# The attention front of a layer, normalised, turned and projected chunk by chunk

**Profile.** The page is one execution under the profiler, slowest core; times in us unless marked ns, Lnnn a source line. Parts: engine busy times, 40 slices in busy tenths (PEclk is TensorE's granted clock), DMA queues, the critical chain, the costliest instruction groups (busy, mean ns, idle before and its releaser), DMA issues.

```text
span 2930.4 us, 104281 instructions
## 1 busy us (share of the span) xinstructions
PE 2819.1 (96%) x26996; PEld 1117.2 (38%) x26997; DVE 2515.6 (86%) x2520; ACT 2405.8 (82%) x4690; POOL 1085.0 (37%) x2867
## 2 busy tenths in 40 slices
PE   6989999999999999999999999999999999979998
PEld 4423333333333333333333333333333333358998
DVE  5689999999999999999999999999999999721111
ACT  4469999999999999999999999999999999922332
POOL 1114444444444444444333333333333333314443
PEclk9979999999999999999999999999999999999999
DMA  6413333333333333333333333333333333475665
GB/s 212 131 36 65 64 59 61 62 65 64 65 63 63 63 61 62 59 65 65 65 64 63 63 64 59 62 61 65 64 65 64 63 63 61 95 260 179 213 217 148
DMA packets 318653, 252.26 MB, mean 86 GB/s; under 512 B 251217, under 2 KB 294487, under 8 KB 300311
## 3 DMA queue, kind: packets, MB, share of 16 engines
q1 hardware_dynamic: 311978, 237.38, 36.4%
q0 software_dynamic: 6640, 14.45, 1.7%
HBM read 188.15 MB, written 30.32 MB: 75 GB/s over the span
## 4 chain that ended last, share of the span: by engine, by line
PE 90%; DVE 3%; DMA 3%; issue 2%; SPq 1%; POOL 1%; ACT 0%; POOLq 0%; DVEq 0%; ACTq 0%
PE pv L576 39%; PE st L549 37%; PE st L676 4%; PE ring L558 3%; PE ring L665 3%; PE ring L518 2%; DVE chunk_max L877 2%; DMA wqk_sb<-xn_rows,block_tokens 2%; SPq L467 0%; DVE stats L817 0%; PE ring L501 0%; PE st L654 0%; SPq L377 0%; DMA o_in<-pv_sb 0%; DMA sum_rows<-x_sb 0%
## 5 line engine op out<-in xcount | busy, mean ns | idle before, releaser
L877 DVE TENSOR_REDUCE chunk_max<-ring 128x1 f32<-128x1024 f32 x2048 | 2376.9, 1216 | 45.5 <-PE ring L558 28.5
L757 ACT ACTIVATE main<-st 128x512 f32<-128x512 f32 x4096 | 2184.6, 599 | 194.9 <-PE st L549 125.8
L576 PE MATMUL pv<-main,v_unit 128*32 128x256 f32 x16384 | 1286.9, 392 | 32.1 <-ACT pv_sb L750 31.6
L549 PE MATMUL st<-queries,keys 51*128 51x512 f16 x4096 | 1269.1, 382 | 12.4 <-issue 11.2
L558 PE MATMUL ring<-keys,queries 48*128 48x512 f16 x4096 | 1268.1, 383 | 7.3 <-DVE chunk_max L877 6.4
L549 PEld LDWEIGHTS st<-queries,keys 51*128 51x128 f16 x4096 | 333.4, 93 | 994.6 <-issue 886.6
L576 PEld LDWEIGHTS pv<-main,v_unit 128*32 128x32 f32 x16384 | 339.9, 108 | 619.4 <-issue 609.3
L1055 POOL TENSOR_TENSOR o_pairs<-o_in 128x256 f32<-128x256 f32 x128 | 93.5, 731 | 766.4 <-DMA o_in<-pv_sb 766.4
L558 PEld LDWEIGHTS ring<-keys,queries 48*128 48x128 f16 x4096 | 341.7, 93 | 68.2 <-issue 58.6
L777 ACT ACTIVATE v_unit<-ring,b_sb 128x128 f32<-128x128 f32 x312 | 97.4, 365 | 210.9 <-PE ring L665 210.7
L1012 POOL TENSOR_TENSOR v_unit<-main,bvr_sb 128x512 f32 (+1 forms) x128 | 162.7, 1271 | 49.4 <-issue 33.5
(11 more groups left out here) (103 smaller groups left out, 955.3 us busy)
## 6 DMA issues: line engine op xcount, KB each, us to landing
keys<-k_parts SPq DMA_DIRECT2D x256, 256.0 KB
keys<-w SPq DMA_DIRECT2D x39, 1024.0 KB
keys<-k_parts SPq DMA_DIRECT2D x256, 128.0 KB
o_in<-pv_sb SPq DMA_DIRECT2D x1024, 32.0 KB, 2.1
main<-w SPq DMA_DIRECT2D x8, 1024.0 KB, 9.9
queries<-max_parts SPq DMA_DIRECT2D x384, 1.0 KB
b_sb<-b SPq DMA_DIRECT2D x39, 128.0 KB, 3.1
x_sb<-x SPq DMA_DIRECT2D x4, 1024.0 KB, 9.5
```

The lines of the kernel that those rows point to most:

```text
L549: nc.tensor.matmul(st[:, j % STBUFS, :], keys[LOW:LOW_END, t, j * P:(j + 1) * P], queries[LOW:LOW_END, t, :], start=True, stop=True).then_ ...
L576: last = nc.tensor.matmul(pv[c:c + VCOL, lo:hi], v_unit[:, t, j, :], probs[:, j % PBUFS, lo:hi], start=(j < 4 and lo == 0), stop=(j >= KT ...
L757: nc.scalar.activation(probs[:, j % PBUFS, :], st[:, j % STBUFS, :], ACT.Exp, scale=0.25).then_inc(st_taken, 1)
L877: nc.vector.tensor_reduce(chunk_max[:, t, c // NKC, c % NKC:c % NKC + 1], ring[:, c % 2, :, :].rearrange("p a b -> p (a b)"), axis=X_AXIS, ...
```

**Timings so far.**

| | before |
|---|---|
| time, median of 3 runs | 2952.71 us (2920.30, 2952.71, 4344.64) |
| profiled execution: its own time, its span | 2932.22 us, 2930.4 us |
| granted TensorE clock over the span | 0.989 |
| busy TensorE, VectorE, ScalarE, GpSimd | 2819.1, 2515.6, 2405.8, 1085.0 us |
| mean busy of the 16 DMA engines: their two queues | 36.4%, 1.7% |

**Task.**

```python
xn = layernorm(x)                                   # rows of 256
qkv = (xn @ Wqkv + bqkv).reshape(b, s, 16, 48)
q, k, v = qkv[..., :16], qkv[..., 16:32], qkv[..., 32:]
attn = softmax(q @ k.T / 4)                         # 16 heads, 4096 x 4096
a = (attn @ v).reshape(b, s, e) @ Wout + bout
expert = argmax(xn @ wr + br)                       # one of 8 for each token
f = (gelu(xn @ w1[expert] + b1[expert])) @ w2[expert] + b2[expert]
out = x + a + f
```

**Patch.** The front is reordered on every engine, and its buffers move so that the order is possible.

- The loads are in another order: the first chunk of x, then the identity, the query and key weights, their biases and two constants, then the other chunks of x and the rest. The old `w_loaded` (14 loads) becomes three semaphores: `ident_loaded` (1), `qk_w_loaded` (4), `w_loaded` (8). One unused load (`identh`) goes.
- `qk_f32` and `qk_stage` move from `wide` into `keys`, and `q_turn` into `pv_sb`; `wide` holds only `xn` in this stage. The load of the constant `c_shift` into `keys` therefore comes after all stores of the items.
- TensorE sums the weights' columns first, then takes for each pair of 512-token chunks the turning of its four tile pairs and then their items. The stores of `xn_rows`, 1 MB each, stand behind the items' stores of every second chunk.
- The loops over the eight chunks are unrolled on SyncE, TensorE, ScalarE and VectorE.

```diff
         def _(sp):
+            load_x(0)
+            sp.dma_start(ident[:, :], c_ident).then_inc(ident_loaded, 16)
+            sp.dma_start(wqk_sb[:, :, :], ...).then_inc(qk_w_loaded, 16)
+            ... bqk_sb, heads, ones: the same semaphore
+            for c in range(1, 4):
+                load_x(c)
...
-            for c in range(4):
-                sp.wait_ge(xn_ready, (c + 1) * CH)
-                sp.dma_start(xn_rows ... xn ...).then_inc(xn_stored, 16)
...
-            with sp.Fori(0, S // 512) as nc_:
+            for nc_ in range(S // 512):
                 for mt in range(4):
                     store_parts(nc_, mt)
                 for mt in range(2):
                     store_tiles(nc_, mt)
+                if nc_ % 2 == 0:
+                    store_xn(nc_ // 2)
+            sp.wait_ge(xn_stored, 4 * 16)
             ... waits for all stores of the items
+            sp.dma_start(keys[SHIFT_AT:LOW_END, :, :], c_shift).then_inc(shift_loaded, 16)

         def _(pe):
+            def turn_pair(n):
+                pe.wait_ge(xn_ready, 2 * n + 2)
+                if n >= 4:
+                    pe.wait_ge(qk_copied, 4 * (2 * (n // 4) - 1) + n % 4 + 1)
+                ... four transposes into bank(n % 4)
             def qk_item(c, mt):
-                wait(pe, qk_copied, 4 * c + mt - 3)
+                if c % 2 == 0:
+                    pe.wait_ge(tr_copied, 2 * c + max(2, mt + 1))
+                else:
+                    pe.wait_ge(tr_copied, 2 * c + 2)
+                    pe.wait_ge(qk_copied, 4 * (c - 1) + mt + 1)
...
+            for c in range(S // 512):
+                if c % 2 == 0:
+                    for n in range(2 * c, 2 * c + 4):
+                        turn_pair(n)
+                if c == 0:
+                    ... the heads' sums
                 for mt in range(4):
                     qk_item(c, mt)

         def _(act):
+            ... wqk_abs, bqk_abs
+            roots(0)
+            copy_turned(0)
+            roots(1)
+            ... balance2
             act.wait_ge(scale_ready, 1)
-            act.wait_ge(xn_stored, 4 * 16)
+            for c in range(S // 512):
+                if c and c % 2 == 0:
+                    copy_turned(c // 2)
                 for mt in range(4):
                     qk_item(c, mt)
+                if 1 <= c <= 2:
+                    roots(c + 1)

         def _(dve):
+            statistics(0)
+            normalise(0)
+            column_sums()
+            statistics(1)
+            scales()
+            normalise(1)
+            for c in range(S // 512):
+                if c == 1:
+                    statistics(2)
+                if c == 2:
+                    normalise(2)
+                    statistics(3)
+                if c == 3:
+                    normalise(3)
                 for mt in range(4):
                     qk_item(c, mt)
```

More of the change, by code:

```diff
@@ L82, in build @@
 def build(nc, x, w_qk, w_vr, b_qk, b_vr, w_out, b_out, w1, b1, w2, b2,
-          c_ident, c_identh, c_before, c_ones, c_heads, c_shift, c_route, c_tokens, out):
+          c_ident, c_before, c_ones, c_heads, c_shift, c_route, c_tokens, out):
     ctx = ExitStack()
@@ L170, in build @@
         ident = sb("ident", [P, P])
-        identh = sb("identh", [P, P], F16)
         heads = sb("heads", [P, P])
@@ L185, in build @@
         newton2 = sb("newton2", [P, TILES])
[L187 to L190, removed]
+        keys_flat = keys[:, :, :].rearrange("p b s -> p (b s)")
+        qk_f32 = keys_flat[:, 0:S].bitcast(F32).rearrange("p (m s) -> p m s", m=4)
+        qk_stage = keys_flat[:, S:2 * S].rearrange("p (m a s) -> p m a s", m=4, a=PARTS)
         wqk_abs = v_flat[:, 0:KH * 2 * E].rearrange("p (k n) -> p k n", k=KH)
         pv_sb = sb("pv_sb", [P, 2, QB])
+        q_turn = pv_sb[:, :, :].rearrange("p b q -> p (b q)").bitcast(F16).rearrange("p (m a s) -> p m a s", m=2, a=PARTS)
         scores = sb("scores", [P, KT, N_EXPERTS])
@@ L205, in build @@
         x_loaded = [sem(f"x_loaded{c}") for c in range(4)]
+        ident_loaded = sem("ident_loaded")
+        qk_w_loaded = sem("qk_w_loaded")
         w_loaded = sem("w_loaded")
@@ L284, in build @@
         SUM_STORES = ((0, CH), (CH, 2 * CH), (2 * CH, 3 * CH), (3 * CH, TILES - 2), (TILES - 2, TILES))
-        W_LOADS = 14
+        W_LOADS = 8
+        QK_W_LOADS = 4
         BIASES = 2 * DMA
@@ L295, in _, with load_x @@
         def _(sp):
-            for c in range(4):
+            def load_x(c):
                 sp.dma_start(x_sb[:, c * CH:(c + 1) * CH, :], xv[:, c * CH:(c + 1) * CH, :]).then_inc(x_loaded[c], 16)
-            sp.dma_start(ident[:, :], c_ident).then_inc(w_loaded, 16)
-            sp.dma_start(identh[:, :], c_identh).then_inc(w_loaded, 16)
-            sp.dma_start(heads[:, :], c_heads).then_inc(w_loaded, 16)
+            load_x(0)
+            sp.dma_start(ident[:, :], c_ident).then_inc(ident_loaded, 16)
+            sp.dma_start(wqk_sb[:, :, :], w_qk.rearrange("(k p) n -> p k n", p=P)).then_inc(qk_w_loaded, 16)
+            sp.dma_start(bqk_sb[:, :], b_qk).then_inc(qk_w_loaded, 16)
+            sp.dma_start(heads[:, :], c_heads).then_inc(qk_w_loaded, 16)
+            sp.dma_start(ones[:, :], c_ones).then_inc(qk_w_loaded, 16)
+            for c in range(1, 4):
+                load_x(c)
             sp.dma_start(wvr_sb[:, :, :], w_vr.rearrange("(k p) n -> p k n", p=P)).then_inc(w_loaded, 16)
             sp.dma_start(bvr_sb[:, :], b_vr.partition_broadcast(P)).then_inc(w_loaded, 16)
-            sp.dma_start(wqk_sb[:, :, :], w_qk.rearrange("(k p) n -> p k n", p=P)).then_inc(w_loaded, 16)
-            sp.dma_start(bqk_sb[:, :], b_qk).then_inc(w_loaded, 16)
             sp.dma_start(wout_sb[:, :, :], w_out.rearrange("(k p) n -> p k n", p=P)).then_inc(w_loaded, 16)
@@ L307, in _ @@
             sp.dma_start(before[:, :], c_before).then_inc(w_loaded, 16)
-            sp.dma_start(ones[:, :], c_ones).then_inc(w_loaded, 16)
             sp.dma_start(route_c[:, :], c_route.partition_broadcast(P)).then_inc(w_loaded, 16)
@@ L311, in _ @@
             sp.dma_start(b1_all[:, :], b1).then_inc(w_loaded, 16)
-            sp.dma_start(keys[SHIFT_AT:LOW_END, :, :], c_shift).then_inc(shift_loaded, 16)
-            for c in range(4):
-                sp.wait_ge(xn_ready, (c + 1) * CH)
-                sp.dma_start(xn_rows[0:S, :].rearrange("(t p) e -> p t e", p=P)[:, c * CH:(c + 1) * CH, :],
-                             xn[:, c * CH:(c + 1) * CH, :]).then_inc(xn_stored, 16)
             sp.wait_ge(zeroed, 2)
@@ L321, in _, with store_xn @@
             sp.dma_start(slot_tokens.rearrange("(p c) o -> p (c o)", p=P), no_tokens[:, :]).then_inc(zeros_stored, 16)
+            def store_xn(c):
+                sp.wait_ge(xn_ready, (c + 1) * CH)
+                sp.dma_start(xn_rows[0:S, :].rearrange("(t p) e -> p t e", p=P)[:, c * CH:(c + 1) * CH, :],
+                             xn[:, c * CH:(c + 1) * CH, :]).then_inc(xn_stored, 16)
             def store_queries(dst, src, nc_, mt, signal):
@@ L483, in _ @@
         def _(pe):
-            pe.wait_ge(w_loaded, W_LOADS * 16)
+            pe.wait_ge(ident_loaded, 16)
             def value_half(kt, k):
@@ L493, in value_half @@
                     ins.then_inc(v_ready, 1)
-            for n in range(TILES // 2):
+            def turn_pair(n):
                 pe.wait_ge(xn_ready, 2 * n + 2)
-                wait(pe, tr_copied, n - 3)
+                if n >= 4:
+                    pe.wait_ge(qk_copied, 4 * (2 * (n // 4) - 1) + n % 4 + 1)
                 for k in range(KH):
@@ L503, in _ @@
                 last.then_inc(tr_ready, 1)
[L504 to L512, removed]
-            def qk_item(c, mt):
-                wait(pe, qk_copied, 4 * c + mt - 3)
+            def qk_item(c, mt):
+                if c % 2 == 0:
[3 more added lines that the diff above has]
+                    pe.wait_ge(qk_copied, 4 * (c - 1) + mt + 1)
                 for k in range(KH):
                     last = nc.tensor.matmul(bank(mt), wqk_sb[:, k, mt * P:(mt + 1) * P],
-                                            xnT[:, k, bass.ds(c * 512, 512)], start=(k == 0), stop=(k == KH - 1))
+                                            xnT[:, k, c * 512:(c + 1) * 512], start=(k == 0), stop=(k == KH - 1))
                 last.then_inc(qk_ready, 1)
+            pe.wait_ge(abs_ready, 2)
             for mt in range(4):
-                pe.wait_ge(tr_copied, TILES // 2 - 3 + mt)
-                qk_item(0, mt)
-            with pe.Fori(1, S // 512) as c:
+                for k in range(KH):
+                    last = nc.tensor.matmul(pv[:, mt:mt + 1], wqk_abs[:, k, mt * P:(mt + 1) * P], ones[:, 0:1],
+                                            start=(k == 0), stop=(k == KH - 1))
+            last.then_inc(cols_ready, 1)
+            for c in range(S // 512):
[3 more added lines that the diff above has]
+                if c == 0:
+                    pe.wait_ge(cols_added, 1)
```

(72 more changed lines are left out.)

**Effect.** New time over old: 1.0073, so slower.

The changed kernel takes 2945.30 us (median of 20 runs, 2941.84 to 2951.22), the kernel before 2923.69 us in the same comparison. The ratio is 1.0073, with a 95% interval of 1.0059 to 1.0087: a loss of 21.6 us between the medians. Two of the 20 runs of the kernel before, 4344.64 and 11655.54 us, lie far outside the others; nothing here explains them, and the median hardly feels them. The profiled execution of before (2932.22 us) lies 8.5 us above its kernel's median, that of after (span 2943.3 us) at its own, so the difference of the two spans, 12.9 us, understates the loss. The 2952.71 us given above as that kernel's median of 3 runs is one of two runs of the 20, with 2953.15 us, that took some 30 us more than the median.

What follows compares the result with a forecast made beforehand. It took TensorE's projection of queries and keys to bound the front: 18 us to the first item, 55 of items, 10.2 of turning, 3 for the clock, 12 us less; with allowances, 2932 becomes 2921 us, range 2903 to 2946.

Steps and rivals of the forecast that it cites:

- The front is bound by TensorE's 55 us of items: First 113 us: items from near 18 us plus 10.2 us of turning end at 83, 86 to 87 instead of 98.3 us.
- The three quarters of the turning under the items: Turning left after the first item starts: 10.2 us of TensorE's 13.6 us, added to 55 us of items.
- The penalty of 3 us for a cold start: Start of the items: about the first item chunk runs at 1.2 GHz, adding 3 us.
- the 3.4 us that I had put for each of these: Ahead of the first item: 3.4 us for the weights' column sums, 3.4 for the first quarter of the turning.
- The low mean clock that I took for the end of TensorE's idle start: Old kernel's front: granted clock 0.67 on average, read as TensorE coming out of its idle start.
- The sum itself: Whole kernel: 12 us less in the front, allowances for stores and shift load, 2932 us becomes about 2921.
- 2 for the stores: Front's store queue: 2 us allowed for four added 1 MB stores, with DMA already 61% busy.
- 0.5 for one more load: Tail before the first maxima scores: half a microsecond for the shift load.
- The tail from the last item to the first maxima scores stays at 15 us: End of the front: value matmuls, last stores and loads the same, so 15 us stays, plus half a microsecond.
- Nothing after the front changes, so that its gain is the kernel's: Everything behind the front: unchanged, so 2932 us for the profiled execution becomes about 2921.
- The way to the slower side that I named, 2945 us: Front: big stores each delay the next chunk's by 4 us, clock low for two or three chunks; near 2945 us.

**Why the prediction missed.**

The forecast was a gain of some 11 us. The measured change is a loss of 21.6 us (2923.7 to 2945.3 us, ratio 1.0073). The time lies just inside the stated range, at the end where the gain is eaten; that is luck, for the way there was not the one that I had named. The main cause: TensorE now runs out of work for 5.9 us just before the first maxima scores, its granted clock falls to 0.50 in that gap, and the following stage, maxima scores and value products in turn, does not raise it again: 69.1 us instead of 38.3. Filling the gap with seven unread matmuls brought the kernel to 2918.0 us. A gap of 6.3 us put into the old kernel, by one more store of 1.5 MB and a wait for it, brought that one to 2958.7 us, with the same stage of 69.1 us.

- **The front is bound by TensorE's 55 us of items, which can start near 18 us and end at 83, or 86 to 87 with a penalty for the clock: near in sum, by terms that cancelled.** The first item started at 16.6 us, and the last ended at 83.5. The three quarters of the turning under the items were put at 10.2 us, from rows of the old kernel in which TensorE was at half clock; they took 6.5 (9.9 in all, 3.4 of them ahead of the items). Stalls had no term in the sum and took 5.0 us: TensorE waited 3.0 us for banks, 1.1 for VectorE and 0.9 for ScalarE's copies.
- **The penalty of 3 us for a cold start: wrong.** The items ran at full clock from the first. The slow start fell on the column sums and the first quarter of the turning, 0.22 and 0.21 us each, and the 3.4 us that I had put for each of these were half-clock times already. The low mean clock that I took for the end of TensorE's idle start, 0.67 between 22 and 43 us of the old kernel, was another thing: TensorE had stopped for 4.1 us and waited for a bank, and the clock was at 0.50 from 28.8 to 42.4 us.
- **The sum itself:** 12 us less, 2 for the stores and 0.5 for one more load make about 2922.5 us from 2932, not 2921. This changes nothing in the account.
- **The tail from the last item to the first maxima scores stays at 15 us, as its last stores and loads are the same, with 2 us allowed for the four 1 MB stores: this step failed.** The tail grew from 15.1 to 20.3 us. TensorE finishes earlier, but the queue's last stores follow the fourth 1 MB store: the queries' stores took 6.8 us from issue to landing, where they took 2.7 before, and the turned queries' 4.2 instead of 2.9. Putting the four 1 MB stores behind the first units' loads cut the tail to 16.1 us, so they are most of its growth. I should have set the tail against TensorE's own supply: it has 14.3 us of value products there, so a tail of 15 us left it idle for 0.8 us before, and each further microsecond became idle time.
- **Nothing after the front changes, so that its gain is the kernel's: this is the step that cost the forecast.** The order of work behind the front did not change, but the clock that it met did, and the first stage there took 30.8 us more. The mean clock of 0.67 between 22 and 43 us of the old kernel already showed the clock low after TensorE had waited; I charged it at the start alone.
- **The way to the slower side that I named, 2945 us, has the measured time by another road.** I had the clock low through the first two or three chunks of items; it was full through all eight and low in the stage behind them.

The Trainium skill, "TensorE: Matmul & The Clock Gate", section "What's actually happening", says of this clock that the default state is throttled and activity releases it. The traces agree in part: the clock was halved within 5.9 us without work, and eight float32 matmuls of 128x512 released it within 8.7 us. But being busy was not enough: TensorE was busy for 68.5 of 69.1 us of the slow stage, and the clock stayed at 0.50.

What stays open: with the gap filled the first maxima scores came 10.4 us earlier than in the old kernel, yet the median fell by 5.3 us only (2923.3 to 2918.0). The traces don't divide this up. Their spans differ by 15.7 us, in part because the traced execution of the old kernel was 8.5 us above that kernel's median, and none at the median was traced. Two places vary between traces: the clock changes level several times in the 60 us behind the stage, and the last 342 to 349 us, from the output projection on, differ by up to 7 us. Why the medians lie closer than the gain of the front was not tried.

**What to carry to other kernels.**

When a stage gets shorter, look at what its engine has to do until the next stage's data land: if that supply is shorter than the tail of stores and loads, the gain becomes idle time of TensorE, and the price can be the whole next stage at half clock: here 30.8 us behind a gap of 5.9. Read the granted clock of every stretch beside the busy time, before and after. Dense matmuls that nobody reads were worth their time here: 6.1 us of them in the gap saved 27.3 us, and 8.7 us of them behind it saved 19.4.

**What the runs showed of the hardware.**

- A stretch of back-to-back matmuls can run at half clock for long: this one (float16 over 48 rows with 512 columns, float32 over 128 rows with 264 columns, two and two) stayed at 0.50 for all of its 69.1 us, in the changed kernel and in the old one with a gap. The same mix held 1.00 for 38.3 us where no gap or one of 0.8 us lay ahead of it, or dense matmuls followed the gap. In these runs what went before it decided its level. Another case: the old kernel's turnings and column sums followed one another without a break from 29.9 us on, and the clock stayed at 0.50 until 42.4 us.
- With the four 1 MB stores moved, a gap of 1.8 us lay in front of this mix, and ten runs fell into two groups about 27 us apart: four near 2913 us at a mean clock of 0.990 to 0.992, six near 2941 us at 0.980 to 0.982. In the traced one, of the slower group, the clock fell some 2.4 us after the mix had begun. With the gap filled none of ten runs was in the slower group (2910 to 2921 us). In the old kernel, whose gap is 0.8 us, 3 runs of 38 took 2949 to 2955 us, at a mean clock of 0.981 or 0.982 instead of about 0.99. No trace was taken of these, so that they lost the clock in the same place is likely but not shown.
- At full clock VectorE was busy for 37.7 of the 38.3 us of this stage and waited for no maxima scores but the first. At half clock it was busy for 39.3 of 69.1 us and waited for TensorE ahead of each of its 32 maxima.
- Behind a 1 MB store in the same queue, stores of 256 KB took 6.8 us (queries) and 4.2 us (turned queries) from issue to landing, where they had taken 2.7 and 2.9.
